# Small layer-norm statistics on GpSimd, one out product per tile for group 1, 16 idle products, and a new order of all engine programs

**Profile.** The page is one execution under the profiler, slowest core; times in us unless marked ns, Lnnn a source line. Parts: engine busy times, 40 slices in busy tenths (PEclk is TensorE's granted clock), DMA queues, the critical chain, the costliest instruction groups (busy, mean ns, idle before and its releaser), DMA issues.

```text
span 142.0 us, 2898 instructions; the slowest of 8 cores (140.5 to 142.0 us)
## 1 busy us (share of the span) xinstructions
PE 132.7 (93%) x1000; PEld 126.0 (89%) x1000; DVE 105.7 (74%) x346; ACT 98.6 (69%) x213; POOL 74.0 (52%) x89
## 2 busy tenths in 40 slices
PE   7959799999999999999999999999999999999950
PEld 4747689888998999998999999998999999999940
DVE  2999698999899799968899507999446706556772
ACT  4176987498899438799498975759856855996510
POOL 3064294029808796389946996414370182805051
PEclk9995999999999999999999999999999999999997
DMA  4699996000007825243000000000000000000422
GB/s 37 222 288 310 339 327 105 0 2 0 0 5 222 252 120 205 95 143 155 5 0 0 0 5 0 0 2 2 5 0 0 0 5 0 0 0 5 147 75 74
DMA packets 3982, 11.18 MB, mean 79 GB/s; under 512 B 576, under 2 KB 1664, under 8 KB 3200
## 3 DMA queue, kind: packets, MB, share of 16 engines
q1 hardware_dynamic: 3824, 10.86, 24.9%
q10 hardware_dynamic: 144, 0.13, 0.3%
HBM read 9.94 MB, written 1.05 MB: 77 GB/s over the span
## 4 chain that ended last, share of the span: by engine, by line
PE 62%; POOL 11%; DVE 8%; issue 7%; ACT 5%; DMA 5%; SPq 1%; POOLq 0%; DVEq 0%; ACTq 0%
PE ps_hid L595 7%; PE ps_hid L596 7%; PE ps_hid L597 7%; PE ps_gate L667 5%; DMA win_raw<-win 5%; POOL hid_lo L568 4%; PE ps_acc L595 4%; PE ps_acc L596 3%; PE ps_acc L597 3%; PE ps_out L686 3%; PE ps_T L622 3%; POOL rows_g L548 3%; PE ps_hid L724 3%; PE ps_beta L656 2%; POOL fdown_lo L539 2%
## 5 line engine op out<-in xcount | busy, mean ns | idle before, releaser
L568 POOL TENSOR_TENSOR hid_lo<-past,hid_hi 128x512 fp32r<-128x512 f32 x18 | 24.2, 1353 | 13.9 <-ACT hid_hi L856 13.9
L1052 ACT ACTIVATE past<-ps_hid,cols_sb 128x256 f32<-128x256 f32 x36 | 15.1, 470 | 10.8 <-PE ps_hid L597 7.3
L595 PE MATMUL ps_hid<-x1T_hi,wup_hi 128*128 128x256 f32 x64 | 18.5, 289 | 0.0
L596 PE MATMUL ps_hid<-x1T_lo,wup_hi 128*128 128x256 f32 x64 | 18.1, 282 | 0.0
L597 PE MATMUL ps_hid<-x1T_hi,wup_lo 128*128 128x256 f32 x64 | 18.0, 282 | 0.0
L595 PE MATMUL ps_hid<-yT_hi,fup_hi 128*128 128x256 f32 x62 | 17.6, 285 | 0.2 <-DVE yT_lo L1316 0.2
L596 PE MATMUL ps_hid<-yT_lo,fup_hi 128*128 128x256 f32 x62 | 17.5, 283 | 0.0
L597 PE MATMUL ps_hid<-yT_hi,fup_lo 128*128 128x256 f32 x62 | 17.4, 281 | 0.0
L1505 DVE TENSOR_TENSOR hid_lo<-ps_hid,hid_hi 128x512 fp32r<-128x512 f32 x13 | 8.9, 688 | 10.1 <-ACT hid_hi L856 10.0
L1052 ACT ACTIVATE ps_hid<-ps_hid,cols_sb 128x256 f32<-128x256 f32 x26 | 10.5, 441 | 7.7 <-PE ps_hid L597 6.2
L595 PEld LDWEIGHTS ps_hid<-x1T_hi,wup_hi 128*128 128x128 f32 x64 | 12.1, 189 | 0.4 <-DVE hid_lo L1505 0.3
(11 more groups left out here) (280 smaller groups left out, 447.5 us busy)
## 6 DMA issues: line engine op xcount, KB each, us to landing
scales<-s SPq DMA_DIRECT2D x2, 1024.0 KB, 7.9
x_in<-x_own SPq DMA_DIRECT2D x4, 256.0 KB, 8.1
past<-x_past SPq DMA_DIRECT2D x2, 512.0 KB, 7.3
wup_raw<-w SPq DMA_DIRECT2D x1, 1024.0 KB, 10.6
wdown_raw<-w SPq DMA_DIRECT2D x1, 1024.0 KB, 13.6
wup_raw<-q SPq DMA_DIRECT2D x1, 1024.0 KB, 8.1
wdown_raw<-q SPq DMA_DIRECT2D x1, 1024.0 KB, 5.9
out<-rows_g SPq DMA_DIRECT2D x3, 256.0 KB, 2.5
```

The lines of the kernel that those rows point to most:

```text
L568: nc.gpsimd.tensor_tensor(low, plain, high.bitcast(F32), ALU.subtract).then_inc(low_done, 1)
L595: nc.tensor.matmul(dst, w_hi, a_hi, start=start, stop=False, **kw)
L596: nc.tensor.matmul(dst, w_hi, a_lo, start=False, stop=False, **kw)
L1052: last = nc.scalar.activation(plain[:, h, :], hidden(q, h), ACT.Silu, bias=bias[:, m:m + 1])
```

**Starting point.**

- time, median of 3 runs: 144.1 us (144.01 to 144.31)
- profiled execution, its own time: 143.82 us
- its span, slowest core (5): 142.0 us (cores 140.5 to 142.0)
- busy, share of the span: PE 132.7 us 93%, DVE 105.7 us 74%, ACT 98.6 us 69%, POOL 74.0 us 52%
- chain that ended last, share: PE 62%, POOL 11%, DVE 8%, issue 7%, ACT 5%, DMA 5%
- idle of PE ahead of its first product with data, waiting for `win`: 1.6 us
- next idle of PE, ahead of the turn of group 1, waiting for ACT: 1.0 us

**Task.**

```python
def attn(x):                                   # x is already layer-normed
    xn = layernorm(x, n1_g, n1_b)
    beta = einsum('btd,kd->btk', xn, in_proj_w)         # 128 = 64 real + 64 imaginary channels
    c = causal convolution of beta_r + i*beta_i with (sigmoid(log_decay) * exp(i*frequency)) ** n
    eig = concat(coupling @ c.real, coupling @ c.imag)  # per head
    out = einsum('btk,dk->btd', eig, out_proj_w)
    x = x + sigmoid(einsum('btd,ed->bte', xn, gate_w) + gate_b) * out
    x2 = layernorm(x, n2_g, n2_b)
    hid = silu(einsum('btd,md->btm', x2, mlp_w1) + mlp_b1)        # 1024 hidden
    return x + einsum('btm,dm->btd', hid, mlp_w2) + mlp_b2

def ffn(x):                                    # x is already layer-normed
    h = layernorm(x, gamma, beta)
    y = silu(h @ dequant(fc1_q, fc1_scales) + fc1_bias)           # 1024 hidden
    return x + 0.5 * (y @ dequant(fc2_q, fc2_scales) + fc2_bias)

x = x + layernorm(attn(layernorm(x)))
x = x + layernorm(ffn(layernorm(x)))
```

**Patch.**

1. The small operations of every layer norm (adding eps, minus mean times factor, the ratio of two norms, the sum of two shifts) leave VectorE. GpSimd does them, for both tiles in one operation, beside the power it already took; VectorE keeps `bn_stats` and `bn_aggr`.
2. `UNJOINED` goes from 2 to 1: group 1's halves are joined by GpSimd, and its out product takes four matmul instructions fewer of eight.
3. Four steps of four idle products (16) in place of eleven (44).
4. All six lists are in another order. At the front, `win` and `ident` are loaded ahead of `past:0`; ScalarE squares the past ahead of moving group 0's turned rows; `swap_parts` is VectorE's; `wgate` and `w1` are loaded last.

```diff
-    UNJOINED = 2
+    UNJOINED = 1
...
-            cols:0 x:0 past:0 coup:0 win:0 x:1 ident:0 past:1 wgate:0 gate_rows:0 win_rows:0 maps:0
-            gain_rows:0 x:2 x:3 wout:0 w1:0 w2:0 later_rows:0""")
+            cols:0 x:0 win:0 ident:0 past:0 x:1 maps:0 coup:0 past:1 wout:0 win_rows:0 x:2 gate_rows:0 x:3
+            later_rows:0 gain_rows:0 w2:0 wgate:0 w1:0""")
         TENSOR = in_order("""
-            warm:0 warm:1 warm:2 warm:3 warm:4 warm:5 warm:6 warm:7 warm:8 beta_bias:0 warm:9 turn_x:0 warm:10
-            turn_spiral:0 beta:0 turn_spiral:1 turn_spiral:2 turn_x:1 turn_spiral:3 past_sum:0 past_sum:1
-            spiral_total:0 past_sum:2 past_sum:3 beta:1 couple:0 state_of_offset:0 state:0 gate_product:0
...
+            warm:0 beta_bias:0 warm:1 warm:2 turn_spiral:0 turn_x:0 warm:3 turn_spiral:1 turn_spiral:2
+            turn_spiral:3 beta:0 turn_x:1 past_sum:0 past_sum:1 past_sum:2 spiral_total:0 past_sum:3 beta:1
+            couple:0 state_of_offset:0 state:0 gate_product:0 turn_x:2 out:0 gate_product:1 beta:2 turn_x:3
+            out:1 gate_product:2 turn_x1:0 beta:3 gate_product:3 up:0 up:1 up:2 turn_x1:1 out:2 up:3 down:0
...
         SCALAR = in_order("""
-            sine:0 half_angle_sine:0 decay_tanh:0 square_sine:0 past_sums:0 swap_parts:0 move_x:0
-            past_squares:0 norm_x:1 high_gate_rows:0 scale_spiral:0 scale_spiral:1 scale_spiral:2
...
+            decay_tanh:0 half_angle_sine:0 sine:0 square_sine:0 past_sums:0 past_squares:0 move_x:0 norm_x:1
+            scale_spiral:0 scale_spiral:1 scale_spiral:2 high_gate_rows:0 move_x:1 scale_spiral:3
...
         VECTOR = in_order("""
-            split_frequency:0 angles:0 angles:1 x_variance:0 powers:0 cosine:0 norm_first:0 spiral:0
-            chunk_turns:0 x_variance:1 x_ratio:0 turn_by_chunk:0 turn_by_chunk:1 offsets:0 x_mean:1
...
+            split_frequency:0 angles:0 angles:1 powers:0 x_variance:0 cosine:0 spiral:0 chunk_turns:0
+            norm_first:0 swap_parts:0 x_variance:1 turn_by_chunk:0 turn_by_chunk:1 past_stats:0 past_stats:1
...
-            def factor(variance, st):
-                pool.wait_ge(var_made, VARIANCE[variance])
-                nc.gpsimd.tensor_tensor(st.r, st.var[:, 0, :], minus_half[:, 0:st.r.shape[1]],
-                                        ALU.pow).then_inc(factor_made, 1)
+            pool_steps = [0]
+
+            def chain(ins):
+
+                pool_steps[0] += 1
+                ins.then_inc(pool_step, 1)
+                pool.wait_ge(pool_step, pool_steps[0])
+
+            def factor(step, st, twice=False, shifted=None):
+
+                n = st.r.shape[1]
+                if shifted is not None:
+                    nc.gpsimd.tensor_scalar(st.part[:, :], st.mv[:, :, 0], -1.0, None, ALU.mult)
+                if twice:
+                    chain(nc.gpsimd.tensor_scalar(st.var[:, 0, :], st.mv[:, :, 1], 1.0 + EPS, EPS * EPS, ALU.mult,
+                                                  ALU.add))
+                else:
+                    chain(nc.gpsimd.tensor_scalar(st.var[:, 0, :], st.mv[:, :, 1], EPS, None, ALU.add))
+                nc.gpsimd.tensor_tensor(st.r, st.var[:, 0, :], minus_half[:, 0:n], ALU.pow).then_inc(factor_made, 1)
+                if shifted is not None:
+                    pool.wait_ge(factor_made, FACTOR[step])
+                    nc.gpsimd.tensor_tensor(st.shift[:, :], st.part[:, :], st.r, ALU.mult).then_inc(shifted, 1)
...
+            def inner_factor(step, st):
+
+                pool.wait_ge(factor_made, FACTOR[step])
+                nc.gpsimd.tensor_tensor(st.squares[:, :], st.var[:, 0, :], st.r, ALU.mult)
+                chain(nc.gpsimd.tensor_scalar(st.var[:, 1, :], st.mv[:, :, 1], EPS, None, ALU.add))
+                chain(nc.gpsimd.tensor_tensor(st.inner, st.var[:, 1, :], minus_half[:, 0:ST], ALU.pow))
+                nc.gpsimd.tensor_tensor(st.ratio[:, :], st.squares[:, :], st.inner, ALU.mult).then_inc(inner_made, 1)
...
-            def take_off_mean(st, sign=-1.0):
-
-                for t in range(ST):
-                    to = slice(t, t + 1)
-                    last = nc.vector.tensor_scalar(st.shift[:, to], st.mv[:, t, 0:1], st.r[:, to], sign, ALU.mult,
-                                                   ALU.mult)
-                return last
...
             def past_variance(h):
-                if h:
-                    variances_of_stats(st_p[h], EPS, twice=True)
-                else:
-                    dve.wait_ge(past_squared, 1)
-                    st = st_p[h]
-                    nc.vector.tensor_scalar(st.var[:, 1, :], st.squares[:, :], 1.0 / D, EPS, ALU.mult, ALU.add)
-                    nc.vector.tensor_scalar(st.var[:, 0, :], st.squares[:, :], (1.0 + EPS) / D, EPS * EPS, ALU.mult,
-                                            ALU.add).then_inc(var_made, 1)
+                variances_of_stats(st_p[h])
...
```

More of the change, by code:

```diff
@@ L272, in build @@
         var_made, factor_made, inner_made = sem("var_made"), sem("factor_made"), sem("inner_made")
-        inner_added, turns_made, parts_made = sem("inner_added"), sem("turns_made"), sem("parts_made")
+        pool_step, turns_made, parts_made = sem("pool_step"), sem("turns_made"), sem("parts_made")
+        x2_shift, z_shift = sem("x2_shift"), sem("z_shift")
         swung, turned = ([sem(f"{n}{g}") for g in range(NG)] for n in ("swung", "turned"))
@@ new lines, in build @@
+            turn_spiral:3 beta:0 turn_x:1 past_sum:0 past_sum:1 past_sum:2 spiral_total:0 past_sum:3 beta:1
+            couple:0 state_of_offset:0 state:0 gate_product:0 turn_x:2 out:0 gate_product:1 beta:2 turn_x:3
+            out:1 gate_product:2 turn_x1:0 beta:3 gate_product:3 up:0 up:1 up:2 turn_x1:1 out:2 up:3 down:0
+            down:1 up:4 down:2 down:3 turn_x1:2 down:4 up:5 up:6 up:7 out:3 down:5 up:8 down:6 up:9 down:7
+            up:10 turn_x1:3 down:8 up:11 down:9 down:10 turn_y:0 up:12 up:13 down:11 down:12 up:14 up:15
@@ new lines, in build @@
+            down:13 down:14 turn_y:1 up:16 up:17 down:15 down:16 up:18 up:19 down:17 turn_y:2 up:20 up:21
+            down:18 down:19 up:22 down:20 turn_y:3 up:23 down:21 up:24 down:22 up:25 down:23 up:26 up:27
+            down:24 up:28 down:25 down:26 down:27 up:29 up:30 down:28 up:31""")
+        SCALAR = in_order("""
+            decay_tanh:0 half_angle_sine:0 sine:0 square_sine:0 past_sums:0 past_squares:0 move_x:0 norm_x:1
+            scale_spiral:0 scale_spiral:1 scale_spiral:2 high_gate_rows:0 move_x:1 scale_spiral:3
+            centre_rows:0 norm_x:2 copy_wout:0 high_wdown:0 gate_tanh:0 move_x:2 norm_x:3 high_wup:0
+            high_wup:1 gate_tanh:1 first_norm:0 move_x:3 first_norm:1 high_wdown:1 gate_tanh:2 plain_x1:0
+            high_x1:0 norm_x1:1 gate_tanh:3 activate:0 activate:1 plain_x1:1 high_x1:1 activate:2 activate:3
+            activate:4 norm_x1:2 plain_x1:2 high_x1:2 activate:5 activate:6 activate:7 activate:8 high_ffn:0
+            high_ffn:1 norm_x1:3 activate:9 activate:10 plain_x1:3 high_x1:3 activate:11 norm_y:0 high_ffn:2
+            plain_y:0 activate:12 high_y:0 activate:13 norm_y:1 activate:14 activate:15 high_ffn:3 plain_y:1
+            high_y:1 activate:16 activate:17 norm_y:2 activate:18 activate:19 plain_y:2 activate:20 norm_y:3
+            high_y:2 activate:21 activate:22 activate:23 plain_y:3 high_y:3 activate:24 activate:25
+            activate:26 scale_z:0 activate:27 scale_z:1 activate:28 activate:29 activate:30 move_last:0
+            activate:31 scale_z:2""")
@@ new lines, in build @@
+        VECTOR = in_order("""
+            split_frequency:0 angles:0 angles:1 powers:0 x_variance:0 cosine:0 spiral:0 chunk_turns:0
+            norm_first:0 swap_parts:0 x_variance:1 turn_by_chunk:0 turn_by_chunk:1 past_stats:0 past_stats:1
+            past_variance:1 rotate_in:0 offsets:0 x_variance:2 x_variance:3 add_swing:0 offset_share:0
+            low_gate_rows:0 past_dots:0 rotate_in:1 scan:0 add_swing:1 turn_back:0 scan:1 turn_back:1
+            first_tile:0 first_tile:1 rotate_in:2 first_residual:1 x1_variance:1 add_swing:2 low_wup:0
+            low_x1:0 low_wup:2 low_wup:3 scan:2 turn_back:2 rotate_in:3 low_hidden:1 first_residual:2
+            low_hidden:2 low_x1:1 low_wdown:3 x1_variance:2 low_hidden:3 dequantise:0 mlp_offset:0
+            low_hidden:4 dequantise:1 add_swing:3 scan:3 turn_back:3 mlp_offset:1 join_turned:3
+            second_residual:0 low_x1:2 first_residual:3 x1_variance:3 low_hidden:7 half_result:0
+            dequantise:2 dequantise:3 low_hidden:9 low_hidden:10 second_residual:1 low_x1:3 low_hidden:11
+            half_result:1 mlp_offset:3 low_ffn:2 low_hidden:12 second_residual:2 low_y:0 low_hidden:14
+            low_hidden:15 half_result:2 low_ffn:3 halve_offset:0 rest_of_z:0 low_hidden:16 second_residual:3
+            low_y:1 half_result:3 low_y:2 rest_of_z:1 rest_of_z:2 rest_of_z:3 low_hidden:22 result:0 low_y:3
```

(119 more changed lines are left out.)

62 lines of the change are left out of this document (2 added, 60 removed).

**Outcome.** Run time went up by 1.3%.

The change made the kernel slower: the ratio of its time to that of the kernel before is 1.0132, 95% interval 1.0080 to 1.0184. The profiled execution took 146.19 us, its slowest core 144.1 us, against 142.0 us before.

What follows compares the result with a forecast made beforehand. TensorE was taken to set the time from about 17 us to the tail. 144.1 us less 0.86 (joined product) and 1.3 (earlier dense start) plus 0.5 (new waits) gave about 142.4 us, between 141.0 and 144.5.

Steps and rivals of the forecast that it cites:

- the allowance for new waits: Whole kernel: four GpSimd operations in a row replace shorter hops, so new waits were set at 0.5 us against the gains.
- The earlier front: Start of TensorE's dense stretch: earlier `win` and squares before the move bring it forward, estimated 1.3 us of 1.96 us.
- The joined product: Group 1's out product: four matmuls in 0.87 us instead of eight in 1.73 us, taking 0.86 us from TensorE's stretch.
- The rival, a half clock because of fewer idle products: Front: half clock may last through past sums and first gate product, costing 3 us, giving 144.9 us; slower had 0.17.
- Statistics off VectorE: Tail from about 17 us: small operations taken from VectorE, such as 14 shifts of 205 ns, are worth nothing by themselves.

**Why the prediction was wrong.**

It forecast 142.4 us, 1.2% faster; the change made the kernel 1.3% slower (ratio 1.0132, 1.0080 to 1.0184). The term that failed is the allowance for new waits: 0.5 us was set against 2.16 us of gains, and taking the new waits away was worth about 3.4 us. The main cause of the outcome is new waits of TensorE, of two kinds: with two loads moved forward the ratio fell from 1.0132 to 1.0051, and with three of GpSimd's ratio steps moved back as well to 0.9893, which is 142.15 us.

- **The larger loss, about 2.3 us (1.0051 to 0.9893): GpSimd's ratio steps in front of `hid_lo`.** Eight operations on 128 x 2 values held GpSimd for 4.75 us, and a low weight part, a row offset and the next group's factor stood behind them; on core 0 TensorE waited 0.6 us at 79 us and 0.8 us at 102 us where the kernel before had two waits of 0.2 us. From the first up product to the last product it was 97.7 us before, up to 99.1 us after, and 97.3 us on most cores once the ratio steps stood later. The prediction knew that four operations in a row would replace shorter hops, and priced it too low: it named no wait that would end behind them in GpSimd's list. Four ratio operations last 1.5 us, in four places, and not all are wanted soon: with the early loads alone the first group's ratio was ready at 69.1 us and VectorE read it at 88.6 us.

- **The smaller loss, about 1.2 us (1.0132 to 1.0051): two late loads and the half clock behind them.** The rows of n1_g and the gate weight were loaded nearly last. On core 6 n1_g landed at 19.2 us, then came 1.26 us of weighting and 0.9 us of centring, and TensorE waited 0.55 us for the result; then it waited 1.02 us for the gate weight, which landed at 24.1 us instead of 15.1 us. The gate weight is what held the first gate product: on all eight cores it starts within 0.2 us of that landing. Three of eight cores then ran from about 25 to 29 us at a granted clock of 0.50, and on core 6 the same products from the first gate product to the second took 5.86 us instead of 4.21 us. As the time is that of the slowest core, three slow cores are enough. The prediction read the new load order only as the earlier `win`; it put nothing for the loads that had been moved back, nor for TensorE coming to them about 1 us sooner than before.

- **The earlier front, forecast 1.3 us: right in size.** In the mean of the cores `win` was waited for until 6.1 us instead of 9.0 us, and group 1 was turned at 15.4 us instead of 16.0 us, only 0.6 us sooner. With the loads moved forward the first gate product started at 22.4 us instead of 23.6 us, 1.1 us sooner. In the change as made it started at 23.8 us: the late loads took all of it.

- **The joined product, forecast 0.86 us: right in the new order, nothing by itself.** In the changed kernel the distance from the second gate product to the first up product fell from 10.22 us to 9.36 us on every core, exactly the 0.86 us. With group 1 joined and nothing else changed it was 10.33 us, and the kernel took 144.00 us, ratio 1.0025 (0.9998 to 1.0052): TensorE waited 0.23 us for VectorE's first tile and spent 0.98 us instead of 0.60 us in the next turn. A stretch without idle time isn't always one that TensorE limits; here VectorE and ScalarE were only tenths of a microsecond behind it, and in the new order they kept up.

- **The rival, a half clock because of fewer idle products: it came, but not where it cost.** It gave 144.9 us. By the durations of the matmuls TensorE did run at half speed at the front, until 11 to 16 us on every core (the turn of group 0 took 0.95 to 1.09 us, against 0.60 to 0.63 us on the five cores of the kernel before that were at 1.00 there; the 0.72 that the prediction read was core 5's). It was over before the past sums and the first gate product, where the rival had it last. The half clock that cost time came at 25 to 29 us, on the three cores that had waited 1.5 or 1.6 us just before, and it was gone with the loads moved forward and still 16 idle products. With 36 idle products in place of 16 the kernel was no faster (ratio 1.0197, 1.0166 to 1.0229), with one core at 0.50 at 26 us and all eight at 0.50 to 0.76 between 10 and 16 us. The Trainium skill, page "TensorE: Matmul & The Clock Gate", section "What's actually happening", says that the clock is set by how busy TensorE has recently been, at half rate when idle and full rate when busy; the trace agrees at 22 to 29 us, where the 0.50 follows 0.61 us of work in 2 us, and at the front, where turns at half speed follow about 4 us without work until 6 us.

- **Statistics off VectorE, forecast to be worth nothing by themselves: they gained nothing, but they cost.** Moved alone, in the old order, they made the kernel 5.1% slower; the new order, with the early loads and with the statistics left on VectorE, was 4.2% slower. In the arrangements tried neither is any use without the other. The prediction had no term for this cost.

Why two of the eight small operations took over 1 us: VectorE multiplied weights by their scales at that time (2.49 us from 67.35 us on core 6), and GpSimd's second operation ended when that did; their neighbours of the same shape took 0.19 to 0.23 us. The Trainium skill, page "SBUF — State Buffer", section "SBUF: two separate sides", has VectorE with two SBUF inputs and GpSimd share a port pair as an exclusive lock held for a whole instruction, and the trace agrees: 1.08 and 1.04 us beside two VectorE instructions of about 1.24 us each. No run changed this overlap, so its share of the 2.3 us is open. Open too is how much of the 1.2 us is the half clock and how much the plain waits, as both went together.

**What to carry to other kernels.**

When work moves to an engine off the critical path, list what stands behind it in that engine's program and which wait of the bottleneck ends there; put results that are read late behind those that are read soon. When a load order changes, read the loads that moved back first, against the time at which the faster front will want them. A saved product counts only where the next engine in the chain has slack, and with eight cores a wait that costs three of them the clock costs the kernel. Where a profile puts a wait down to nothing, compare its end with the landings of the loads that the product reads.

**What the runs showed of the hardware that was not expected.**

- A stretch of idle products followed by a gap does not keep the clock. With 24 idle products ahead of the row sums and waits of 1.5 to 3.4 us in sum behind them, all eight cores had a granted clock of 0.50 to 0.76 from 10 to 16 us; in the kernel before, with 36 ahead, three of eight had 0.72 to 0.74 there.
- A granted clock of 1.00 early in the span need not be full speed. With four idle products ahead and 4 us of idle time behind them all eight cores are listed at 1.00 from 10 to 16 us, but four matmuls that take 0.60 us at full speed took 0.95 to 1.09 us at 10.4 to 11.0 us.
- How long TensorE waited doesn't decide alone whether the clock falls. Ahead of the same gate product cores 2 and 4 of the changed kernel waited 1.3 us and stayed at 1.00, while cores 5, 6 and 7 waited 1.5 to 1.6 us and fell to 0.50; but with 20 idle products more core 0 waited 1.4 us and stayed at 1.00, and core 3 waited 1.4 us and fell to 0.50.
